# Attention by halves of the queries, a lead of 20 maxima tiles, one output bank, and a ring of seven PSUM banks

## What was changed

A group is cut into two halves of 375 queries, so there are 12 sections of 12 B tiles instead of 6 of 24. The maxima are combined, turned and loaded as rows of the queries once per half (12 times, 4 loads each) instead of once per group (6 times, 2 loads each). The lead is 20 A tiles (12 + 8) instead of 31, the side steps are packed closer beside it, and fewer A tiles are repeated. PV gathers in bank 7 alone, which ScalarE empties once per half. The tiles use banks 0 to 6 as a ring: every tile takes the next two banks, and a tile on banks 6 and 0 is read with two instructions. Layer norm and gate of batch item 0 move: its statistics come in half 8, its application goes from VectorE to GpSimd, and its gate tiles stand in the last half but one. The probabilities have four slots of a half instead of two of a whole row.

```diff
-LEAD = TILES + 7
+HALF = TILES // 2
+LEAD = HALF + 8
+RING = 7
-PV_COLS = ((0, 188), (188, 375), (375, 563), (563, 750))
-PV_FROM = HG + 1
+PV_BANK, PV_SLOTS = 7, 4
+PV_COLS = ((0, 188), (188, 375))
+PV_STEP = {4: (0, 1), **{k: (k - 3,) for k in range(5, HALF)}}
+PV_LAST = range(HALF - 3, HALF)
-COPY_O = {3: 0, 4: 1}
-MT_AT = 18
+COPY_O = 1
+MT_AT = 5
-BESIDE = {5: (("V", 0, 0),), 6: (("V", 0, 1),), 7: (("V", 0, 2),), 9: (("Q", 0),), 10: (("Q", 1),), 12: (("XA", 0),), 13: (("XA", 1),),
-          14: (("XB", 0), ("XB", 1)), 15: (("P", 0, 0),), 16: (("P", 0, 1),), 18: (("P", 1, 0),), 19: (("P", 1, 1),), 21: (("P", 2, 0),),
-          22: (("P", 2, 1),), 24: (("V", 1, 0),), 25: (("V", 1, 1),), 27: (("V", 1, 2),)}
+BESIDE = {4: (("V", 0, 0),), 5: (("V", 0, 1),), 6: (("V", 0, 2),), 7: (("Q", 0),), 8: (("Q", 1),), 9: (("XA", 0), ("XA", 1)), 10: (("XB", 0), ("XB", 1)),
+          11: (("P", 0, 0),), 12: (("P", 0, 1),), 13: (("P", 1, 0),), 14: (("P", 1, 1),), 15: (("P", 2, 0),), 16: (("P", 2, 1),),
+          17: (("V", 1, 0),), 18: (("V", 1, 1),), 19: (("V", 1, 2),)}
-TIMES = {0: 2, 1: 2, 2: 2, 3: 2, 4: 3, 8: 4, 11: 4, 12: 2, 13: 2, 17: 3, 20: 3, 23: 3, 26: 2, 28: 4, 29: 4, 30: 4}
+TIMES = {0: 2, 1: 2, 2: 2, 3: 2}
-PREP_AFTER = {1: (("F", 0),), 3: (None,), 5: (("F", 1),), 8: (("F", 2),), 10: (("F", 3),), 13: (("O", 0),)}
+GEXP_AT = NPAIR - HALF
+PREP_AFTER = {2: 0, 4: 1, 6: 2, 8: 3}
...
+def half_schedule(s):
+    tiles = []
+    for k in range(HALF):
+        a = HALF * s + k + LEAD
+        if a < NPAIR:
+            tiles.append(("A", a, k))
+        elif k == MT_AT and s + 1 < NHALF:
+            tiles.append(("M", s + 1, k))
+        tiles.append(("B", HALF * s + k, k))
+        if k == TURN_O and s > 0 and s % 2 == 0:
+            tiles.append(("O", s // 2 - 1, k))
+        if s == NHALF - 2 and k in PREP_AFTER:
+            tiles.append(("F", PREP_AFTER[k], k))
+    return tiles
...
+def ring_banks(tiles):
+    at, places = 0, []
+    for kind, _, _ in tiles:
+        if at == RING - 1 and kind not in "AB":
+            at = 0
+        places.append(tuple(sorted((at, (at + 1) % RING))))
+        at = (at + 2) % RING
+    return places
...
+        def parts_of(there):
+            lo, hi = pair_banks(there)
+            return [(0, 2, slot(there, TP))] if hi == lo + 1 else [(r, r + 1, ps[0:TP, there[r]:there[r] + 1, 0:HC]) for r in range(2)]
...
+            def ffn_apply(m):
+                pool.wait_ge(side_done, side_number(("XB", 1)))
+                pool.wait_ge(rstd2_ready, m + 1)
...
-            def copy_outputs(G, q):
-                act.wait_ge(pv_done, 6 * G + 6)
+            def copy_outputs(s):
+                G, _, _, hq = of_half(s)
+                act.wait_ge(pv_done, J * (s + 1))
                 wait(act, o_turned, G)
+                nc.scalar.activation(OT[:, HC * hq:HC * hq + HC], ps[:, PV_BANK, 0:HC], ACT.Copy).then_inc(o_copied, 1)
...
+            def att(s):
+                for tile in SECTIONS[s]:
+                    kind, n, k = tile
+                    if kind != "B":
+                        continue
+                    i, c = divmod(k, 2)
+                    act.wait_ge(b_done, n + 1)
+                    wait(act, pv_done, J * s + i + 1 - PV_SLOTS)
+                    for r0, r1, scores in parts_of(BANKS[tile]):
+                        ins = nc.scalar.activation(probs[:, (J * s + i) % PV_SLOTS, 2 * c + r0:2 * c + r1, :], scores, ACT.Exp, scale=qks[0:TP, 8:9])
+                    ins.then_inc(exp_done, 1)
+                    if k == COPY_O and s > 0:
+                        copy_outputs(s - 1)
...
             def amax(a, s):
                 dve.wait_ge(a_done, a + 1)
-                V_.tensor_reduce(negm[:, a % TILES, :], slot(s, TP), axis=AX.X, op=MAX, negate=True).then_inc(max_done, 1)
+                for r0, r1, scores in parts_of(s):
+                    ins = V_.tensor_reduce(negm[:, a % TILES, r0:r1], scores, axis=AX.X, op=MAX, negate=True)
+                ins.then_inc(max_done, 1)
...
-                        a_tile(TILES * G + k + LEAD, s, (2 + (G == 0)) if k == PV_FROM - 1 else 3 if G == 0 and k < PV_FROM else 1)
+                        a_tile(n, there, 3 if s == 0 and k < 4 else 2 if k == 3 else 1)
...
-                    if kind == ("A" if ("A", k) in tiles else "B"):
-                        if G > 0 and k < len(PV_LAST):
-                            pv_parts(G - 1, (PV_LAST[k],))
-                        if k >= PV_FROM:
-                            pv_parts(G, (k - PV_FROM,))
+                    if kind == ("A" if HALF * s + k < LAST_A else "B"):
+                        if s > 0 and k < len(PV_LAST):
+                            pv(s - 1, PV_LAST[k])
+                        for part in PV_STEP.get(k, ()):
+                            pv(s, part)
```

More of the change, by code:

```diff
@@ L70, with pair_banks @@
 PK_UQ = H * R + H
-def schedule(outputs=True, a_tiles=TILES):
+def half_schedule(s):
     tiles = []
[L78 to L82, removed]
-    return tiles
[L86 to L98, removed]
+    for k in range(HALF):
[9 more added lines that the diff above has]
+            tiles.append(("F", PREP_AFTER[k], k))
+    return tiles
+def ring_banks(tiles):
[6 more added lines that the diff above has]
+    return places
+def pair_banks(s):
+    return (2 * s, 2 * s + 1) if isinstance(s, int) else s
 class Chain:
@@ L360, in stack_parts, with tiles_there, of_half @@
                     for stack, which, slots in ((qs, 0, QSLOTS), (ks, 1, KSLOTS)) for s in range(3) if slots[s] == part for r in range(2)]
[L362 to L372, removed]
+        FIRST = [("P", i, 0) for i in range(4)] + [("A", n, 0) for n in range(LEAD)]
+        SECTIONS = [half_schedule(s) for s in range(NHALF)]
+        RING_TILES = [tile for tiles in SECTIONS for tile in tiles]
+        PLACES = [(tile, pair_banks(p % 3)) for p, tile in enumerate(FIRST)]
+        PLACES += [(tile, there) for tile, there in zip(RING_TILES, ring_banks(RING_TILES))]
+        BANKS = dict(PLACES)
+        TURN_IN = {tile: i for i, (tile, _) in enumerate(PLACES)}
+        def tiles_there(n, banks):
+            found = []
+            for bank in banks:
+                for tile, there in PLACES[n - 1::-1] if n > 0 else ():
+                    if bank in there:
+                        if tile not in found:
+                            found.append(tile)
+                        break
+            return found
+        def of_half(s):
+            G, hq = divmod(s, 2)
+            return G, G // G3, G % G3, hq
         LATE = {"stats": {1: (0, 1), 2: (2, 3)}, "apply": (3, 4), "turn": (5, 7), "gate": 9, "turn_g": 10}
@@ L427, in load_stack, with load_maxrows @@
                             sp.dma_start(dst, src).then_inc(stacks_loaded[b][g], 16)
-            def load_maxrows(G):
-                b, g = divmod(G, 3)
-                sp.wait_ge(mT_ready, G + 1)
+            def load_maxrows(s):
+                G, b, g, hq = of_half(s)
+                sp.wait_ge(mT_ready, s + 1)
                 for r in range(2):
                     rows = slice(HROWS * r + KROWS, HROWS * r + BROWS)
-                    sp.dma_start(qs[rows, b, 2 * g:2 * g + 2, :], mTs[TILES * r:TILES * r + TILES, :]).then_inc(maxrows_loaded[G % 2], 16)
+                    for c in range(2):
+                        m0 = HALF * r + HALF // 2 * c
+                        sp.dma_start(qs[rows, b, 2 * g + c, HC * hq:HC * hq + HC], mTs[m0:m0 + HALF // 2, :]).then_inc(maxrows_loaded[s % 2], 16)
             def store_y(m, j0, n, after):
@@ L445, in _ @@
             for g in range(G3):
+                load_maxrows(g + 1)
                 load_stack(1, g)
-            for G in range(1, NGROUP):
-                load_maxrows(G)
+            for s in range(G3 + 1, NHALF):
+                load_maxrows(s)
             for n in range(3):
@@ L587, in _ @@
             add_attention(0, 2)
+            ffn_pow(0)
+            ffn_apply(0)
             add_attention(1, 0)
-            ffn_pow(0)
             route(0)
@@ L714, in gate_exp @@
                 nc.scalar.activation(sc[:], lg[:], ACT.Exp).then_inc(gexp_ready, 1)
-            def copy_outputs(G, q):
-                act.wait_ge(pv_done, 6 * G + 6)
+            def copy_outputs(s):
+                G, _, _, hq = of_half(s)
+                act.wait_ge(pv_done, J * (s + 1))
                 wait(act, o_turned, G)
[L719 to L726, removed]
-                        gate_exp(0)
[L728 to L736, removed]
+                nc.scalar.activation(OT[:, HC * hq:HC * hq + HC], ps[:, PV_BANK, 0:HC], ACT.Copy).then_inc(o_copied, 1)
[12 more added lines that the diff above has]
+                        copy_outputs(s - 1)
+                    if n == GEXP_AT:
+                        gate_exp(0)
             def ffn(v):
@@ L748, in ffn @@
                 if v == 0:
-                    for q in range(2):
-                        copy_outputs(NGROUP - 1, q)
+                    copy_outputs(NHALF - 1)
```

(145 more changed lines are left out.)

122 lines of the change are left out of this document (60 added, 62 removed).

## The program it belongs to

```python
h = tok(x)                               # frames, DFT, mel, log, DCT, projection: (16, 750, 192)
# attention, 12 heads of 16
q = split(n @ V_Q @ U_Q + bias_q); k = split(n @ V_K @ U_K + bias_k); v = split(n @ V_V @ U_V + bias_v)
attn = softmax(einsum(q @ M_U, M_V @ k) * scale)
h = h + einsum('bhst,bhtd->bhsd', attn, v)
# feed-forward: 8 experts of 96, gate with the best 2 of the best groups, and a shared expert
h = h + sum_e w[e] * (swiglu((n2 @ W1[e] + B1[e]) * (n2 @ W3[e] + B3[e])) @ W2[e] + B2[e]) + shared(n2)
```

## Baseline

| | |
|---|---|
| time, median of 3 runs | 373.3 us (372.47 to 376.53) |
| span of the profiled execution, slowest core | 372.4 us |
| spans of the 8 cores | 368.8 to 372.4 us |
| granted TensorE clock, mean of each core | 0.979 to 0.994 |
| TensorE busy | 346.0 us (93%) |
| VectorE busy | 275.8 us (74%) |
| ScalarE busy | 226.5 us (61%) |
| GpSimd busy | 77.3 us (21%) |
| reductions of A tiles, VectorE | 144, mean 935 ns |
| exponentials of B tiles, ScalarE | 144, mean 888 ns |

### Profiler output for the unedited kernel

One profiled execution on the slowest core, in us unless ns is written; L12 is line 12 of the kernel. 1 busy time (PEld: TensorE's weight loads), 2 busy tenths in 40 slices (PEclk: granted clock), 3 DMA queues, 4 the chain that ended last, 5 costly groups with the idle time before them and its releaser, 6 DMA issues.

```text
span 372.4 us, 7559 instructions; the slowest of 8 cores (368.8 to 372.4 us)
## 1 busy us (share of the span) xinstructions
PE 346.0 (93%) x3039; PEld 174.6 (47%) x3039; DVE 275.8 (74%) x532; ACT 226.5 (61%) x309; POOL 77.3 (21%) x135
## 2 busy tenths in 40 slices
PE   6898999989999999999999989989999999999995
PEld 2465564543333333333333334545665665666563
DVE  1275688988988988979889641497776788777774
ACT  1156668538887887878788889447443345433440
POOL 7011178060001001001010108921000794000000
PEclk9959999999999999999999999999999999999998
DMA  5691402012200000000000000000000000100100
GB/s 111 170 326 46 103 12 63 0 45 74 68 9 2 3 2 3 1 2 2 3 2 2 3 2 3 2 0 2 0 2 29 4 1 2 33 0 3 31 2 31
DMA packets 7517, 11.12 MB, mean 30 GB/s; under 512 B 2513, under 2 KB 6117, under 8 KB 7482
## 3 DMA queue, kind: packets, MB, share of 16 engines
q1 hardware_dynamic: 6588, 9.82, 9.3%
q10 hardware_dynamic: 702, 0.53, 0.8%
q0 software_dynamic: 192, 0.29, 0.3%
HBM read 5.95 MB, written 1.15 MB: 19 GB/s over the span
## 4 chain that ended last, share of the span: by engine, by line
PE 65%; ACT 15%; DVE 12%; issue 5%; DMA 2%; ACTq 0%; DVEq 0%
PE ps L1177 61%; ACT big L733 12%; DVE negm L935 4%; DVE work L1064 2%; DMA pack<-in_tokpack 2%; PE ps L1290 2%; PE ps L1421 1%; DVE onrm L965 1%; ACT work L746 1%; DVE work L1080 1%; DVE work L1079 1%; ACT OT L719 0%; DVE rsum L962 0%; ACT hn L694 0%; DVE work L1072 0%
## 5 line engine op out<-in xcount | busy, mean ns | idle before, releaser
L935 DVE TENSOR_REDUCE negm<-ps 125x2 f32<-125x750 f32 x144 | 130.5, 935 | 16.6 <-PE ps L1177 15.6
L733 ACT ACTIVATE big<-ps,qks 125x750 f32<-125x750 f32 x144 | 125.3, 888 | 28.5 <-PE ps L1177 28.2
L1177 PE MATMUL ps<-big,V 125*32 125x188 f32 (+1 forms) x1152 | 74.6, 334 | 2.6 <-ACT big L733 1.9
L1177 PE MATMUL ps<-parts_x,wAh 128*128 128x375 f16 (+1 forms) x224 | 59.6, 323 | 1.5 <-ACT work L746 0.8
L1177 PE MATMUL ps<-k_all,q_all 48*128 48x375 f16 x376 | 53.3, 325 | 6.4 <-DVE negm L935 1.1
L1064 DVE SCALAR_TENSOR_TENSOR work<-ps,fb,work 128x375 f32<-128x375 f32 (+1 forms) x56 | 31.4, 602 | 31.9 <-PE ps L1177 16.3
L746 ACT ACTIVATE work<-ps,fb,wsc 128x375 f32<-128x375 f32 (+1 forms) x56 | 34.0, 658 | 32.5 <-PE ps L1177 32.4
L1177 PE MATMUL ps<-q_all,k_all 50*128 50x375 f16 x288 | 48.1, 330 | 1.9 <-DVE negm L935 0.8
L1177 PEld LDWEIGHTS ps<-big,V 125*32 125x32 f32 x1152 | 23.4, 108 | 28.9 <-issue 25.2
L760 ACT ACTIVATE work<-work 128x375 f32<-128x375 f32 (+1 forms) x28 | 14.5, 516 | 35.8 <-DVE work L1072 35.7
L1177 PE MATMUL ps<-parts_x,wAl 128*128 128x375 f16 (+1 forms) x112 | 36.1, 323 | 0.0
(11 more groups left out here) (205 smaller groups left out, 398.0 us busy)
## 6 DMA issues: line engine op xcount, KB each, us to landing
work<-in_w SPq DMA_DIRECT2D x3, 864.0 KB, 15.7
q_all<-parts_x SPq DMA_DIRECT2D x34, 46.9 KB, 2.1
k_all<-parts_x SPq DMA_DIRECT2D x32, 46.9 KB, 2.1
big<-in_x SPq DMA_DIRECT2D x2, 468.8 KB
q_all<-in_w SPq DMA_DIRECT2D x1, 864.0 KB, 11.7
out<-h0t SPq DMA_DIRECT2D x3, 281.2 KB
w2s<-in_w SPq DMA_DIRECT2D x1, 576.0 KB
parts_x<-in_lowrank ACTq DMA_DIRECT2D x1, 360.0 KB
```

The costliest lines, as they stand in the source:

```text
L733: nc.scalar.activation(probs[:, i % 2, 2 * c:2 * c + 2, HC * half:HC * half + HC], slot(s, TP), ACT.Exp, scale=qks[0:TP, 8:9]).then_inc(ex ...
L935: V_.tensor_reduce(negm[:, a % TILES, :], slot(s, TP), axis=AX.X, op=MAX, negate=True).then_inc(max_done, 1)
L1177: return nc.tensor.matmul(o, l, r, start=start, stop=stop)
```

## Timing with the edit

Change in run time: +9.0%.

The changed kernel takes 407.1 us (median of 6 runs, 406.1 to 408.5) where the kernel before takes 373.2 us: 1.090 times as long, 95% interval 1.084 to 1.096. The interval rests on the runs in which the two dies ended within 1% of each other. The profiled execution spans 404.1 us.

What follows compares the result with a forecast made beforehand. Projections were taken to bound the lead, VectorE's reductions the joint stage, and exponentials the stage after it. Minus 7, minus about 10 and plus 11 sum to minus 6 us: 367 us, range 361.5 to 372.5.

Steps and rivals of the forecast that it cites:

- lead: Before the first score tile with probabilities: paced by matrix projections, it shrinks to 32 us from 38.7, minus 7.
- exponentials alone: Stage after the last reduction: it shrinks from 31 tiles to 20, minus about 10 us.
- joint stage: Reductions beside exponentials: grows from 113 pairs to 124 at 1.075 us a pair, 133 us for 122, plus 11.
- the rest: The network behind the attention, from about 234 us on: stays as it was.
- the 1.72 us for a projection with one bare tile: In the lead: time taken for a projection with one bare maxima tile, giving the estimate of 32 us.
- The ring: Seven banks in the joint stage: may remove VectorE's 0.22 us wait, but splits a seventh of the tiles over two instructions.
- The way to the slower side: Copy of the one output bank stalls ScalarE, then VectorE, a microsecond per half: 1.14 us a joint pair, about 375 us.

## Afterwards

### Why the prediction was wrong

The prediction was 367 us: lead (from the first reduction of a maxima tile to the first exponential) minus 7, exponentials alone (behind the last reduction) minus 10, joint stage between them plus 11, the rest unchanged. Measured were 407.1 us.

The main cause of the outcome is TensorE's clock in the lead. The granted clock fell to 0.50 (1.2 GHz) from about 43 to 104 us on the slowest core, and the lead took 55.0 us there, against 34.0 us on a core of the same execution whose clock held through it. These 21 us are the larger part of the 34 us lost. The fall begins at a wait of 0.26 us ahead of the first V projection, where the change had taken away a maxima tile: in four kernels with that wait, 19 of 32 cores fell at it; in four without it (the kernel before, the same without its repeats, the changed kernel with the lead of before, and one with the wait filled), none of 32 cores fell there. With repeats of maxima tiles put back into the changed kernel the median is 406.1 us, and 393.3 and 394.4 us in the two of six runs in which no core took over 392.5 us; with six more matmuls that fill the wait it is 390.0 us, and no core falls before 75 us. Whether the pause itself or the missing dense work in front of the projections lets the clock fall was not separated.

Lead, forecast minus 7 from the durations of the rows at full clock: this is the step that failed. It priced the tiles beside the projections by their time on TensorE alone and gave the clock no term, neither in the sum nor as a way to the slower side. It measured plus 16.4 us on the slowest core (55.0 against 38.6 us). At full clock it would have been minus 4.6 (34.0 us): right in kind, but the 1.72 us for a projection with one bare tile were too low. (From copy to copy the two rows of the lead before give 3.94 us, not 3.93, which changes nothing.) The repeats as such were not the point: without them the kernel before takes 374.7 us, ratio 1.002.

Exponentials alone, forecast minus 10: 22.3 us against 30.0, so minus 7.7. Right in kind. Among the gate tiles, which now follow each other more closely, ScalarE waits 2.53 and 1.99 us for TensorE on core 2 (at 222.54 and 227.20 us), and the clock dips for a few us; on a core of the kernel with the repeats back whose clock stayed at 1.00 the stage takes 21.0 us. No run took this apart.

Joint stage, forecast 1.075 us a pair, plus 11: 1.16 us a pair on a core with its clock up, 1.18 on the slowest, plus 22 to 25 us. Eleven more pairs, at 1.12 to 1.16 us, are 12 to 13 us of it, about as the sum had it. Two terms were mis-sized.
- The ring was taken to help and to cost only split tiles. It gives no depth, since each tile still waits for the third one back, and it costs a second wait of TensorE ahead of each tile. Over the 124 pairs, leaving out the waits that an earlier one covers took the stage from 144.3 to 140.6 us, 3.7 us, and six banks, where no tile is split, to 138.9 us, another 1.7 us. An undisturbed pair rose from 1.02 to 1.065 us by the second wait, and is back at 1.02 us with seven banks and one wait.
- What is left with six banks is 1.12 us a pair against 1.08, another 5 us. At each half TensorE does two products in a row and an exponential waits 0.70 us there, VectorE combines the maxima twice as often, and the copy of the output stands in ScalarE's chain. These were not taken apart; they are read from the trace, not shown by a run.

With the lead of 31 tiles of before, and so 113 pairs in both kernels, halves and ring together cost 6.8 us in the joint stage (128.6 against 121.8 us), 1.14 us a pair. Why a pair costs 1.16 us with the short lead stays open.

The way to the slower side that the prediction named, a stall of ScalarE at the copy of the one output bank at 1.14 us a pair and 375 us, came near the price of a pair and was wrong in kind. The copy starts without a wait (158.76 us on core 2, as the exponentials ahead of it end) and adds its own 0.48 us. The clock was no part of it.

The rest, forecast unchanged, took 2.0 us more (141.4 against 139.4 us); its cause stays open.

Even with the clock up the change would not have won. With the repeats back and six banks instead of seven, a core at 1.00 through the lead spans 374.6 us (first reduction at 38.7 us); a core of the kernel before that starts alike (38.8 us) spans 368.8 us.

### What to carry to other kernels

Before taking work off a busy TensorE, look at what stands behind it: a filler tile may be covering a wait, and where a wait of a quarter microsecond opened here, the clock halved on more than half of the cores and stayed so for tens of microseconds. A ring of banks gives depth only if the youngest tile that holds one of the new banks is further back than before: count that distance, and count the waits that each tile then needs. When cores that run the same program end 20 us apart, compare their granted clocks stage by stage; one execution then holds both arms of the experiment.

### What the runs showed of the hardware

A fall of the granted clock to 0.50 came at a pause of only 0.26 us in an otherwise busy stretch, on 19 of 32 cores, while pauses of 0.47 and 0.76 us ten microseconds later passed without one on all eight cores of the kernel with the first pause filled. After the fall at the first pause it stayed low for 20 to 60 us, although TensorE was 9 to 10 tenths busy. In one and the same execution the cores' mean clocks lay between 0.907 and 0.973 and their spans between 404.1 and 382.2 us.

In the changed kernel with the lead of before, a small operation of VectorE with two operands in SBUF took 5.54 us instead of 0.18 us, from 54.63 to 60.17 us, until two operations of GpSimd, back to back, had ended (60.14 us). The Trainium skill, SBUF — State Buffer, section "SBUF: two separate sides", says that a VectorE operation with two SBUF inputs and a GpSimd operation that reads SBUF take a shared port pair as an exclusive lock for the whole instruction. By that rule, the trace agrees, and more: the operation of VectorE did not get in between the two of GpSimd.

A second wait that had long been met still cost TensorE 0.08 to 0.09 us at a tile on its critical chain: 0.14 us from the end of an exponential to the next tile with two waits, 0.06 us with one wait and six banks, 0.05 us with one wait and seven.
